# Last self attention: the row maxima taken as b + relu(a − b), with ScalarE and a fused VectorE pass in place of four VectorE reductions

### Which function is being tuned?

```python
def _msa(x, w_qkv, w_proj):
    b, n, d = x.shape
    qkv = (x @ w_qkv).reshape(b, n, 3, H, DK)
    q = qkv[:, :, 0].transpose(0, 2, 1, 3)
    k = qkv[:, :, 1].transpose(0, 2, 1, 3)
    v = qkv[:, :, 2].transpose(0, 2, 1, 3)
    attn = jnp.einsum('bhnd,bhmd->bhnm', q, k) * (1.0 / np.sqrt(DK))
    attn = jax.nn.softmax(attn, axis=-1)
    y = jnp.einsum('bhnm,bhmd->bhnd', attn, v)
    y = y.transpose(0, 2, 1, 3).reshape(b, n, d)
    return y @ w_proj
...
x = x + _msa(_layernorm(x, ln1_w, ln1_b), w_qkv, w_proj)
```

### What does the change do?

It acts on the stage `l3a` alone. With a and b the scores of a query against the first and the second half of the keys, the maximum over both halves is the maximum of b + relu(a − b). GpSimd writes `Kd`, the first half of K minus the second, in bf16, in place of the first half of `Kb`. For each block of 128 queries and two heads TensorE writes a − b ("apart") into two banks, ScalarE copies both with Relu to `above` in one pass of 1024 columns, TensorE writes b ("max") into two banks, and VectorE adds `above` and takes the maximum of each head in one fused pass, straight into `W`. So a step has two matmuls of "apart" and two of "max" where it had four of the old kind, one more ScalarE pass, and two VectorE passes where it had four. `halves` and the step that merged it go. The evacuation of jobs after the first unit and the copy of `pv` into `raw` go from ScalarE to VectorE. The banks of the ring are fixed in rotation, the one that neither pass uses taking jobs, outs and the turn. The order within a step and at the border of two units is new: before, the value product of the last step of a unit followed the first scores of the next; now it precedes them, and the turn stands at the end of the unit, behind the last "max" and the first "apart" of the unit after.

```diff
+    def take():
+        bank = 6 if relus % 2 else 4
+        return bank, ring[bank]
...
+    def apart(u, k):
+        nonlocal relus
+        lo = 4 + relus % 2
+        events.append(("apart", (lo, lo + 1), (ring[lo], ring[lo + 1]), relus, held[relus - 2] if relus > 1 else None, u, k))
+        relus += 1
+        ring[lo] = ring[lo + 1] = ("relu", relus)
+
+    def maxima(u, k):
+        nonlocal dves, tops
+        other = 4 + 2 * (tops % 2)
+        events.append(("max", (5, other), (ring[5], ring[other]), tops, u, k))
+        ring[5], ring[other] = ("dve", dves + 1), ("dve", dves + 2)
+        dves, tops = dves + 2, tops + 1
+        held.append(dves)
...
+    for k in range(steps):
+        apart(0, k)
+        job(*pieces[k], pool=slots)
+        maxima(0, k)
+    for piece in pieces[steps:]:
+        job(*piece, pool=slots)
     low("q", 0, 1)
+    apart(1, 0)
     turn(0)
...
     for u in range(units):
-        done = 0
         for i in range(NT):
+            if i == 0 and n:
+                events.append(("value", n - 1))
+                events.append(("sums", u - 1))
             events.append(("score", n, u, i))
-            todo = range(done, done + paces[i]) if u + 1 < units else range(0)
-            done += len(todo)
-            if i == NT - 1 and u + 1 < units:
-                turn(u + 1)
-            maxima(u + 1, todo[0:1])
+            for e in jobs.get((u, i), ()):
+                job(*e)
+            for t in outs.get((u, i), ()):
+                out(t // NT, t % NT)
+            if u + 1 < units:
+                maxima(u + 1, i)
             if u and i in (1, 2):
                 events.append(("part", i - 1, u - 1))
-            if n:
+            if i:
                 events.append(("value", n - 1))
-            if u and i == 0:
-                events.append(("sums", u - 1))
-            maxima(u + 1, todo[1:2])
-            for e in jobs.get((u, i), ()):
-                job(*e)
             for e in lows.get((u, i), ()):
                 low(*e)
-            for t in outs.get((u, i), ()):
-                out(t // NT, t % NT)
-            maxima(u + 1, todo[2:])
+            if i + 1 < NT and u + 1 < units:
+                apart(u + 1, i + 1)
+            if i + 1 == NT and u + 2 < units:
+                apart(u + 2, 0)
+            if i + 1 == NT and u + 1 < units:
+                turn(u + 1)
...
+                if kind == "k" and h == 0:
+                    spread_done(pool, kind, g, 1)
+                    pool.tensor_tensor(Kd[g % 2][:], K[g % 2][:, 0:CH], K[g % 2][:, CH:S], ALU.subtract).then_inc(s["low_ready"], 1)
+                    return
...
-            def maxima(banks, u, k):
+            def maxima(banks, u, k, keys):
                 b, g, h = parts_of(u)
-                pe.wait_ge(s["low_ready"], max(low_at["q", g, h], low_at["k", g, k % 2]))
-                at, keys = h * CH + k // 4 * P, slice(k % 2 * CH, k % 2 * CH + CH)
+                pe.wait_ge(s["low_ready"], max(low_at["q", g, h], low_at["k", g, 0], low_at["k", g, 1]))
+                at = h * CH + k // 2 * P
                 for e in range(2):
-                    j = 2 * (k // 2 % 2) + e
+                    j = 2 * (k % 2) + e
                     rows = slice(32 * j, 32 * j + 32)
-                    last = nc.tensor.matmul(bank_of(banks[e]), Qb[g % 2][rows, at:at + P], Kb[g % 2][rows, keys], start=True, stop=True, tile_position=(32 * j, 0))
-                last.then_inc(s["max_psum"], 1)
-
-            def turn(out, u):
-                pe.wait_ge(s["mx_ready"], u + 1)
+                    last = nc.tensor.matmul(bank_of(banks[e]), Qb[g % 2][rows, at:at + P], keys[g % 2][rows, -CH:], start=True, stop=True, tile_position=(32 * j, 0))
+                return last
+
+            def turn(out, u, dves):
+                pe.wait_ge(s["bank_done"], dves)
                 for t in range(4):
                     last = nc.tensor.transpose(out[:, t * P:(t + 1) * P], W[:, u % 2, t, :], c.ident[:])
                 last.then_inc(s["turned_psum"], 1)
...
-            def keep_sums(u):
-                act.wait_ge(s["value_done"], (u + 1) * NT)
-                if u >= 2:
-                    act.wait_ge(s["ot_ready"], u - 1)
-                nc.scalar.activation(raw[u % 2][:], pv[:], ACT.Copy).then_inc(s["raw_ready"], 1)
+            def rise(n, held):
+                act.wait_ge(s["apart_psum"], n + 1)
+                if held is not None:
+                    act.wait_ge(s["bank_done"], held)
+                nc.scalar.activation(above[:, n % 2, :, :], ring[:, n % 2:n % 2 + 2, :], ACT.Relu).then_inc(s["above_ready"], 1)
...
-                elif e[0] == "job":
+                elif e[0] == "job" and e[3] <= begin:
...
+            def evacuate(ps, m, kind, at):
+                dve.wait_ge(s["job_psum"], m)
...
+            def maxima(banks, n, u, k):
+                dve.wait_ge(s["above_ready"], n + 1)
+                dve.wait_ge(s["max_psum"], n + 1)
                 for e in range(2):
-                    col = k // 4 * 4 + 2 * (k // 2 % 2) + e
-                    nc.vector.tensor_reduce(halves[:, k % 2, col:col + 1], bank_of(banks[e]), AX.X, ALU.max).then_inc(s["bank_done"], 1)
+                    col = 32 * (2 * (k % 2) + e) + 16
+                    over = above[:, n % 2, e, :]
+                    nc.vector.tensor_tensor_reduce(over, bank_of(banks[e]), over, 1.0, -3e38, ALU.add, ALU.max,
+                                                   W[:, u % 2, k // 2, col:col + 1]).then_inc(s["bank_done"], 1)
+
+            def keep_sums(u):
+                dve.wait_ge(s["value_done"], (u + 1) * NT)
+                if u >= 2:
+                    dve.wait_ge(s["ot_ready"], u - 1)
+                nc.vector.tensor_copy(raw[u % 2][:], pv[:]).then_inc(s["raw_ready"], 1)
...
                 dve.wait_ge(s["bank_done"], dves)
-                if u == 0:
-                    dve.wait_ge(s["rows_set"], 1)
-                nc.vector.tensor_tensor(W[:, u % 2, :, :].rearrange("p t (j d) -> p t j d", d=32)[:, :, :, 16],
-                                        halves[:, 0, :].rearrange("p (t j) -> p t j", j=4),
-                                        halves[:, 1, :].rearrange("p (t j) -> p t j", j=4), ALU.max).then_inc(s["mx_ready"], 1)
-                dve.wait_ge(s["mx_ready"], u + 1)
                 dve.wait_ge(s["turned_psum"], u + 1)
```

More of the change, by code:

```diff
@@ L674, in plan_self, with job, out @@
     events = []
-    rings, slots = deque((4 + i, None) for i in range(3)), deque((i, None) for i in range(4))
-    acts = dves = 0
+    slots = deque((i, None) for i in range(4))
+    acts = dves = tops = relus = 0
+    held, ring = [], {4: None, 5: None, 6: None}
     def low(kind, g, h):
         events.append(("low", kind, g, h))
-    def job(kind, *at, pool=rings):
+    def take():
+        bank = 6 if relus % 2 else 4
+        return bank, ring[bank]
+    def job(kind, *at, pool=None):
         nonlocal acts
-        bank, freed = pool.popleft()
+        bank, freed = pool.popleft() if pool else take()
         acts += 1
         events.append(("job", bank, freed, acts, kind, *at))
[L686 to L694, removed]
+        if pool is None:
+            ring[bank] = ("act", acts)
+        else:
+            pool.append((bank, ("act", acts)))
+    def apart(u, k):
[11 more added lines that the diff above has]
+        held.append(dves)
     def turn(u):
         nonlocal dves
-        bank, freed = rings.popleft()
+        bank, freed = take()
         events.append(("turn", bank, freed, dves, u))
         dves += 1
-        rings.append((bank, ("dve", dves)))
-    def out(b, t, pool=rings):
+        ring[bank] = ("dve", dves)
+    def out(b, t):
         nonlocal dves
-        bank, freed = pool.popleft()
+        bank, freed = take()
         events.append(("out", bank, freed, dves, b, t))
         dves += 1
-        pool.append((bank, ("dve", dves)))
+        ring[bank] = ("dve", dves)
     events.append(("norm", 0))
@@ L721, in plan_self @@
     low("k", 0, 1)
-    order = [2 * s + h for h in range(2) for s in range(steps // 2)]
     pieces = [("v", 0, i, 1) for i in range(NT)] + [("q", 0, CH + i, 256) for i in (0, 256)]
[L724 to L727, removed]
+    for k in range(steps):
[4 more added lines that the diff above has]
+        job(*piece, pool=slots)
     low("q", 0, 1)
+    apart(1, 0)
     turn(0)
@@ L749, in plan_self @@
             (15, 3): [8], (15, 4): [9], (15, 5): [10], (15, 6): [11]}
-    paces = (3, 2, 2, 2, 3, 2, 2, 0)
     side = {(0, 2): [("x1", 0)], (0, 5): [("x1", 1)], (1, 2): [("norm", 2)], (1, 6): [("norm", 3)], (4, 2): [("x1", 2)], (4, 5): [("x1", 3)]}
@@ L779, in plan_self @@
     for t in range(4, 7):
-        bank, freed = rings.popleft()
-        ends.append((bank, freed, dves + t - 4, 1, t))
+        ends.append((t, ring[t], dves + t - 4, 1, t))
     events += [("early", *e) for e in ends]
@@ L794, in self16 @@
     U = B * QUADS * 2
-    plan = plan_self(U, 16)
```

(66 more changed lines are left out.)

### What does the profiler show before the change?

How to read it: one execution, slowest core, us unless ns; L and a number is a source line. 1 busy time by engine, 2 the same in 40 slices (tenths; PEclk the granted TensorE clock), 3 DMA queues, 4 the chain that set the end, 5 groups by cost and what they waited for, 6 DMA issues and landing times. The chain is left out here.

```text
span 3167.2 us, 41876 instructions
## 1 busy us (share of the span) xinstructions
PE 2891.3 (91%) x16085; PEld 1600.0 (51%) x16085; DVE 1626.1 (51%) x3316; ACT 1276.5 (40%) x1810; POOL 1283.9 (41%) x1028
## 2 busy tenths in 40 slices
PE   7999899999999999897988999978996899988798
PEld 3576444444444444343577888833433233323587
DVE  3635655554564665485651122156664777785400
ACT  4442444444444444355411111134433565565232
POOL 2241466665677656702253222215674210000443
PEclk9999999999999999898999999989998999999899
DMA  1410100000000000000035555420001000000476
GB/s 56 110 36 1 39 19 6 24 6 6 8 9 6 6 6 1 1 1 29 1 130 199 192 201 203 176 80 6 7 7 44 6 9 8 11 10 1 169 211 178
DMA packets 76857, 175.74 MB, mean 55 GB/s; under 512 B 19549, under 2 KB 54290, under 8 KB 63860
## 3 DMA queue, kind: packets, MB, share of 16 engines
q0 software_dynamic: 21744, 118.63, 10.8%
q1 hardware_dynamic: 54916, 54.43, 5.7%
HBM read 141.70 MB, written 27.64 MB: 53 GB/s over the span
## 5 line engine op out<-in xcount | busy, mean ns | idle before, releaser
L1597 POOL TENSOR_TENSOR l1x_added<-l1x_added,l1x_probs 128x1024 f32<-128x1024 f32 x224 | 527.5, 2355 | 164.1 <-ACT l1x_probs L1895 140.4
L1895 ACT ACTIVATE l1x_probs<-l1x_slots 128x1024 f32<-128x1024 f32 x256 | 262.1, 1024 | 322.0 <-PE l1x_slots L1721 320.9
L1158 DVE TENSOR_REDUCE l3a_halves<-l3a_ring 128x1 f32<-128x512 f32 x512 | 324.0, 684 | 87.8 <-PE l3a_ring L1000 84.0
L2022 DVE TENSOR_REDUCE l1x_tops<-l1x_ring 128x1 f32<-128x512 f32 x512 | 325.2, 685 | 47.7 <-PE l1x_ring L1677 47.7
L1117 ACT ACTIVATE l3a_probs<-l3a_slots 128x1024 f32<-128x1024 f32 x256 | 248.1, 1021 | 166.0 <-PE l3a_slots L1021 166.0
L1714 PE MATMUL l1x_slots<-l1x_Q,l1x_K 64*128 64x512 f32 x1152 | 301.7, 601 | 4.1 <-DVE l1x_acc L2071 1.8
L1737 PE MATMUL l1x_pv<-l1x_probs,l1x_V 128*64 128x512 f32 x1024 | 240.2, 599 | 0.0
L3689 DVE TENSOR_TENSOR l2f_hh<-l2f_sg,l2f_hid 128x256 f32<-128x256 f32 (+1 forms) x184 | 69.8, 381 | 218.8 <-ACT l2f_sg L3536 218.8
L952 POOL TENSOR_TENSOR l3a_OT<-l3a_raw,l3a_rsum 128x512 f32<-128x512 f32 x16 | 20.3, 1266 | 395.2 <-DVE l3a_rsum L1189 395.2
L3536 ACT ACTIVATE l2f_sg<-l2f_hid 128x256 f32<-128x256 f32 (+1 forms) x184 | 64.6, 352 | 281.3 <-PE l2f_hid L3452 279.0
L3452 PE MATMUL l2f_hid<-l2f_xgT,l2f_gate 128*128 128x256 f32 (+1 forms) x736 | 167.7, 351 | 2.3 <-ACT l2f_xgT L3523 1.5
(11 more groups left out here) (733 smaller groups left out, 5342.8 us busy)
## 6 DMA issues: line engine op xcount, KB each, us to landing
l1x_w<-in_l_qkv SPq DMA_DIRECT2D x16, 384.0 KB, 3.1
slots_in<-zeros SPq DMA_DIRECT2D x1, 4992.0 KB, 18.3
l2f_yg<-rows_out SPq DMA_DIRECT2D x8, 512.0 KB, 5.6
l2f_xg<-slots_in SPq DMA_DIRECT2D x15, 272.0 KB, 3.6
slots_in<-zeros SPq DMA_DIRECT2D x1, 2944.0 KB, 19.4
x<-in_x SPq DMA_DIRECT2D x4, 512.0 KB, 7.8
l1x_xn<-in_l_w SPq DMA_DIRECT2D x2, 1024.0 KB, 5.3
x<-x SPq DMA_DIRECT2D x4, 512.0 KB, 2.9
```

What stands on the lines that cost most here:

```text
L1158: nc.vector.tensor_reduce(halves[:, k % 2, col:col + 1], bank_of(banks[e]), AX.X, ALU.max).then_inc(s["bank_done"], 1)
L1597: ins = nc.gpsimd.tensor_tensor(added[h][:], added[h][:], probs[:, n % PROBS, :, :], ALU.add)
L1895: ins = nc.scalar.activation(p, s2[m % 2], ACT.Exp)
L2022: ins = nc.vector.tensor_reduce(tops[:, e * NT + t, h:h + 1], bank, AX.X, ALU.max)
```

### What were the times without the change?

| what | value |
|---|---|
| median of 3 runs (lowest, highest) | 3165.43 us (3159.75, 3169.63) |
| profiled execution, its span | 3168.9 us, 3167.2 us |
| mean granted TensorE clock, whole span | 0.971 |
| granted clock in each of 2500:2600, 2600:2700 and 2700:2800 us | 1.00 |
| busy in 2600:2700 us: PE, DVE, ACT, POOL | 92.38, 73.21, 58.52, 6.62 us |
| exponentials of the stage, first and last start | 2458.5 us, 2920.1 us |
| reductions of the stage (L1158), first and last start | 2432.4 us, 2889.3 us; 512 of 684 ns |
| `lifted` on VectorE (L1174), one | 692 ns |
| 128x512 product of two float32 tiles on GpSimd (L952), one | 1266 ns |

### Did it help?

The kernel now needs 0.98% more time.

The kernel takes 3196.31 us (median of 4 runs, 3189.45 to 3199.60) where the kernel before takes 3165.83 us: a ratio of 1.0098, 95% interval 1.0087 to 1.0110, so 31 us slower. The profiled execution took 3199.6 us, the longest of the four; its span is 3197.9 us at a mean granted clock of 0.963.

The account below looks back on a forecast made before the run. TensorE was taken to pace the last self attention's 128 steps, with a 3.3 us chain of scores and exponentials behind it. Terms: -13 in the loop, +15 at borders, +3 before the loop, +5 us; forecast 3170 us, range 3149 to 3188.

Parts of the forecast that it names:

- The stretch ahead of the loop: Before the loop: eight blocks in a chain, 23 us, about what the reductions took, but beginning 3 us later.
- The 2.9 us of the forecast: Each block before the loop: apart 0.39, Relu 1.02, max 0.39, fused pass 0.77 us and hand-overs, 2.9 us.
- The start: Before the loop: the blocks begin when the subtraction of both halves of K is done, 3 us more.
- The gain inside a unit: In the loop: most of TensorE's 27.1 us waiting on VectorE goes, about half under the 3.3 us chain; 13 us gained.
- The Relu: In each loop step: 1.02 us, fitting into ScalarE's idle time of 1.15 us, under the next scores.
- two fused passes: On VectorE in each loop step: 0.77 us a pass, so 1.6 us a step in place of 2.7.
- The loss at the border: At 15 unit borders values precede scores, and the next step lacks a value product: 1 us each, 15 us lost.
- The loop as a whole: The loop's 128 steps: 13 us gained by fewer waits against 15 us lost at unit borders.
- The strongest way out: In the loop: border's value product hides behind the turn, jobs fill other steps; most of 27 us kept, about 3148 us.

### Why was the prediction wrong?

The forecast was 3170 us, range 3149 to 3188; the kernel takes 3196.31 us, ratio 1.0098 to the kernel before. The main cause is the stretch ahead of the loop: from the copy of the second half of K to the first exponential it takes 50.58 us in place of 27.56, 23.0 us more, where the forecast had 3. The rest of the loss is the loop, 10.0 us longer (29.3 us lost at its unit borders, 19.3 gained inside the units); what follows it is 2.3 us shorter.

- **The stretch ahead of the loop, forecast at +3 us.** This is the step that failed. The stretch was put together as eight blocks of "apart", Relu, "max" and fused pass, 2.9 us each by the durations of the loop, and a start 3 us later. The clock and a late Q were not in it, and the later start was priced too low.
  - *The clock.* TensorE had no work for 6.43 us, as the subtraction of K needs both halves, and then ran all eight blocks at a granted clock of 0.50 (1.2 GHz), 4.06 us each. With matmuls without use put into the gaps the clock was 1.00, a block took 2.93 us, and the stretch 9.0 us less; the kernel took 3180.40 us. The 2.9 us of the forecast are thus right, but only at full clock. Of the clock the Trainium skill, in TensorE: Matmul & The Clock Gate, "What's actually happening", says that a gate passes half or all of the pulses, by how busy the array has lately been; the trace agrees, with 0.50 behind the idle stretch and 1.00 in the filled one.
  - *A late Q.* The new plan puts the projection of the second half of the first Q behind the last block, and the first "apart" of the second unit, which needs it, ahead of the turn (the transposition of the maxima, on which the first scores wait). TensorE works in order and waited 5.25 us. With that projection made early the stretch was 7.0 us shorter and the kernel took 3184.82 us.
  - *The start.* The first block begins 5.3 us later (2437.30 against 2431.98 us). It waits for both halves of K, for the subtraction and, behind it on GpSimd, for the copy of the second half. This was forecast at 3. It was read from the traces, not tried.
  - With both, the early projection and the matmuls without use, the stretch was 34.6 us, 16.0 less, so the two add up; 7.0 of the 23.0 us remain. The start explains 5.3 of them. The rest is the length of the chain itself: at full clock it took 23.9 us from the first "apart" to the last fused pass, where the reductions before took 22.1 us.
- **The gain inside a unit, forecast at 13 us.** The mechanism, that fewer waits on VectorE let steps come down to the time that scores and exponentials take in turn, was right: 83 of 112 steps take 3.20 us, where 27 did before. TensorE's matmuls of maxima still wait 15.7 us for VectorE, but 14.2 of these lie in the first steps of units, where the exponentials are waited for anyway. The sum of the steps inside a unit fell by 19.3 us (402.1 to 382.8). It was undersized, in part because one "max" and one "apart" a unit, some 0.7 us of TensorE's work, left these steps for the border. The Relu fitted beside the exponentials at 1026 ns, and two fused passes take 1.3 us, not 1.6.
- **The loss at the border, forecast at 15 us.** It measured 29.3 us (58.6 to 87.9). The value product ahead of the scores was seen and priced at about its 1 us. The four borders without a job lost 1.24 us each (3.28 to 4.52), near that price; the eleven others lost 2.2 us each in the mean. Not seen: before, the last step of a unit had no maxima at all and now holds a "max" and an "apart" (some 0.7 us), and the jobs and the turn share one spare bank and wait for VectorE. With the value product put back behind the scores, and the turn ahead of the last "max" (a kernel that leaves the maxima of a unit's last block to those of an earlier unit), the loss at the borders shrank by 7 us only. With the jobs moved a step later 15.5 us left the borders and 10 to 13 came up behind them. The border's cost is thus mostly work of TensorE heaped in one step, beside a step that has room for one projection and not for more. How much the maxima, the value product and the waits for the spare bank each weigh was read from single borders and is not settled by a run.
- **The loop as a whole, forecast at +2 us.** It measured +10.0 us in the profiled execution, and +2.8 and +5.2 us in two kernels with the same loop, those with the early projection and with the matmuls without use. In those two the units gain 26.5 and 24.1 us, against the same 29.3 lost at the borders: that +2.8 lies so near the forecast is luck, as the gain and the loss were both priced too low and the misses cancel. What sets the +10.0 apart from these are single steps of 4.0 to 4.8 us behind a border, where TensorE runs at the low clock for a time: the mean granted clock of the loop is 0.96, against 0.99 before and with the early projection, and 0.50 in one such step of 4.80 us. This was not in the forecast. The same page of the Trainium skill, in "A second HAM failure mode: psum-queue depth-cycling", tells of a bf16 kernel whose matmuls go round the PSUM banks with short idles between them, and whose clock swings between its levels. The trace agrees as far as the swing goes, with steps of 4.70 and 4.80 us among those of 3.20. That the short idles cause it here is not shown: the same waits of 0.91 and 0.56 us stand behind the border in the kernel with the early projection, where that step ran at full clock.
- **The strongest way out, that the border's value product hides and jobs fill the other steps,** did not come about: the value product stands in full, 0.99 us, between the turn and the scores, and the kernel takes 3196.31 us, not about 3148.

### What carries over to other kernels?

Cost the prologue of a pipelined stage by itself, with its own waits and its own clock: durations of the steady loop held there only at full clock, and here eight short blocks in a serial chain behind one idle stretch cost 9 us by the clock alone. When a plan's order is rebuilt, follow each in-order queue for an instruction that needs something late and stands ahead of one that doesn't. Sum the bottleneck engine's work step by step, not on average: a step that already sits on another limit can take only a little of what a heaped step gives up.

### What did the runs show of the hardware that was not expected?

- The low clock outlasted the idle stretch that came before it: with 6.43 us idle ahead and 0.91 to 0.96 us between two blocks, TensorE stayed at 0.50 for 33.1 us. The clock in turn lengthened the chain, by 1.13 us a block.
- The fused pass with an accumulator is two entries on VectorE, one of 688 ns and one of 83 ns that starts before the first has ended; the second pass of a pair starts 0.61 us after the first:

```profile
2440.61 0.69 DVE L1206 CUSTOM_DVE_ANT_0 l3a_above<-l3a_ring,l3a_above 128x512 f32<-128x512 f32 x1 [26.59 <-PE l3a_ring L1025]
2441.22 0.08 DVE L1206 DVE_READ_ACCUMULATOR2_ANT l3a_W<- 128x1 f32 x1
2441.22 0.69 DVE L1206 CUSTOM_DVE_ANT_0 l3a_above<-l3a_ring,l3a_above 128x512 f32<-128x512 f32 x1
```
